# Attention with a diagonal correction: the correction moved to VectorE, the c sum and the small work of the second query half re-ordered

## The chip, the core and the metric

The kernel runs on one core of one Trainium2 chip. Its engines work side by side, each through its own list of instructions in order, and wait for one another on semaphores: PE (TensorE) multiplies matrices, DVE (VectorE), ACT (ScalarE) and POOL (GpSimd) work element by element, and SP (SyncE) issues the transfers. An instruction that waits holds back all that stands behind it on its own engine. The metric is the device time of the whole program in microseconds.

## What is computed

```
def _forward(x, W_qkv, b_qkv, W_vconv):
    q, k, v = jnp.split(x @ W_qkv + b_qkv, 3, axis=-1)
    scores = jnp.where(tril, jnp.einsum('bid,bjd->bij', q, k) / sqrt(d), -inf)
    A = softmax(scores)
    C = w0 * v_prev + w1 * v + w2 * v_next
    out = jnp.einsum('bij,bjc->bic', A, C)
    return out - diagonal(A)[:, :, None] * (w2 * v_next)
...
x = layernorm(x + _forward(x, ...))
h = gelu(x @ ternary(W1).T + b1)
x = layernorm(x + h @ ternary(W2).T + b2)
```

x has 8 batches of 1024 rows of 512 elements in float32. v_prev and v_next are v one row earlier and one row later. Of the attention output the diagonal's share is taken off: the weight that a row gives to itself, times w2 times the next row of v.

## The kernel before, in words

Each float32 product on PE is made of three products of rounded parts (a high part and the remainder, written by ACT as `..._hi` and by DVE as `..._lo`). The attention is written out for one batch in eight iterations `it` of 128 query rows; seven batches run in a loop and the last one is written out after it, since it also prepares the second stage. The second stage (16 chunks of 512 rows, from about 872 us on) is not touched.

PE's list of one batch. At `it` = 0 and `it` = 4 it makes four y tiles (12 matmuls each) that turn x into queries for half a batch. Every iteration makes a tile of v three rows of tiles ahead (`it` + 3), the scores of `it`, the transposes of the exponentials of `it` - 1, and the output tile ("av") of `it` - 2. After the eighth iteration come av(6), the transposes of tile 7, the first three v tiles of the next batch ("next"), and av(7). The y, v and av tiles take turns in two PSUM banks (`main_ps`), in the order that `bank_order` lists. PE may write a tile only when DVE has emptied the one before the last (`main_free` waits on `main_taken`): y(1,0) needs v(6) emptied, y(1,1) needs av(1), y(1,2) needs y(1,0), and so on.

What the other engines do for a tile:

- y: ACT writes the high part (line 607), DVE the remainder (`y_low`, line 759), which empties the bank.
- v: DVE adds the bias (`v_out`, line 770); SP shifts the rows by one into `v_prev` and `v_next`; POOL multiplies the three taps and adds two of them (`taps_of`, lines 698 to 706, four instructions of 128x512); DVE adds the third (`c_add`, line 807); ACT rounds it (`c_high`, line 653) and DVE takes the remainder (`c_low`, line 812). `c_sum` has two buffers, so POOL's taps of tile i + 1 wait until `c_low` of tile i - 1 is done.
- scores: DVE masks the diagonal block and takes the row maximum (`row_max`, lines 798 and 800), ACT the exponential (line 617), and DVE the reciprocal of the row sum and the diagonal's weight (`row_scales`, lines 775 to 781). The transposes are split like the rest (`probs_hi` on ACT, `probs_low` on DVE, line 790).
- the diagonal's share: ACT multiplies the tap of v_next by the negative weight in place (`scale_diag`, line 659), and POOL adds that to the rows of x (`rest`, line 714).
- av: DVE scales the output by the reciprocal and adds the rows (`residual`, line 820), takes mean and variance (lines 824 and 828); POOL makes the inverse deviation (`inv_std`), DVE a shift (`shift_of`, line 833), ACT the normalized rows (`normalize`, line 665), and SP stores them (line 419) and loads four tiles later rows into the same buffer (`load_rows`, line 412).

SP may shift v_next of tile i only when `rest` of tile i - 4 is done (`rest_ready`). At the end of a batch ACT and DVE split the next batch's x (`split_x`, lines 599 and 753) in four pieces; the first v tile of the next batch needs the first piece, the third one the second. In the last batch SP also loads the weights of the second stage (line 383, four pieces of 1 MB).

## Time and profile before

| | |
|---|---|
| time, median of 3 runs | 1821.1 us (1820.49 to 1821.99) |
| the profiled execution's own time | 1825.14 us |
| its span, first to last instruction | 1823.1 us |
| mean granted TensorE clock | 0.983 |
| busy in the span | PE 97%, DVE 60%, POOL 36%, ACT 28% |
| chain that ended last | PE 85%, DVE 5%, POOL 5% |

Times inside the trace are microseconds from the start of the span; a row of the timeline gives the start, the length, the engine, the line, and in brackets the idle time before it and what ended it.

### The profile page before, as it was taken

The page shows a single profiled execution, that of the slowest core. Times are in us where ns is not written, and L with a number is a line of the kernel's source. Part 1 is how long each engine was busy: PE and PEld are TensorE (multiplying, and loading weights), DVE is VectorE, ACT ScalarE, POOL GpSimd, SP SyncE. Part 2 cuts the span into 40 slices and gives each one's busy share as a digit, 9 for nine tenths or more (in the row PEclk, how much of TensorE's full clock was granted, in tenths as well). Part 3 has the DMA queues.
Part 4 walks back from the last instruction along what each step waited for, and adds up shares of the span by engine and source line. Part 5 has one row for each costly group of instructions (what it writes and reads, how often), then busy time and mean ns, then how long its engine had stood idle before and what let it go on. Part 6 is the DMA issues. An engine that isn't in the chain of part 4 may idle for free.

```text
span 1823.1 us, 23692 instructions
## 1 busy us (share of the span) xinstructions
PE 1764.3 (97%) x8018; PEld 1465.8 (80%) x8018; DVE 1093.7 (60%) x2124; ACT 517.4 (28%) x855; POOL 647.4 (36%) x647
## 2 busy tenths in 40 slices
PE   9999999999999999989799999999999999999998
PEld 6787887878788887778688888888888888888886
DVE  3576566566576566556894556555665556555554
ACT  2242423333242423346122222221222212222221
POOL 1657557464757556454201202111111202112020
PEclk9999999999999999989999999999999999999999
DMA  6324242412324242447413331233213331233201
GB/s 207 102 65 150 69 149 64 144 58 92 126 63 155 69 148 65 138 145 242 148 32 93 93 69 38 77 92 92 46 52 86 92 92 23 69 92 92 69 1 46
DMA packets 209774, 170.70 MB, mean 94 GB/s; under 512 B 138576, under 2 KB 140880, under 8 KB 209232
## 3 DMA queue, kind: packets, MB, share of 16 engines
q1 hardware_dynamic: 209744, 170.33, 32.1%
q8 instruction: 16, 0.26, 0.1%
q14 instruction: 14, 0.11, 0.0%
HBM read 87.44 MB, written 33.55 MB: 66 GB/s over the span
## 4 chain that ended last, share of the span: by engine, by line
PE 85%; DVE 5%; POOL 5%; issue 2%; DMA 1%; ACT 1%; SPq 0%; POOLq 0%; DVEq 0%; ACTq 0%
PE psum L464 32%; PE psum L1043 25%; PE psum L1029 25%; PE psum L500 1%; POOL v_next L703 1%; POOL c_sum L698 1%; POOL v_prev L706 1%; POOL v_prev L700 1%; PE psum L574 1%; DVE c_lo L812 1%; DVE c_sum L807 1%; POOL rows L714 1%; DVE diag_junk L776 1%; DVE rows L820 0%; DVE bn L824 0%
## 5 line engine op out<-in xcount | busy, mean ns | idle before, releaser
L1043 PE MATMUL psum<-w2t,hid_hi 128*128 128x512 f32 x1024 | 399.9, 391 | 9.2 <-DVE hid_lo L1139 9.2
L1029 PE MATMUL psum<-x1T_hi,weights 128*128 128x512 f32 x1024 | 399.1, 390 | 0.9 <-issue 0.9
L1043 PE MATMUL psum<-w2t,hid_lo 128*128 128x512 f32 x1024 | 399.9, 391 | 0.0
L1029 PE MATMUL psum<-x1T_lo,weights 128*128 128x512 f32 x1024 | 398.7, 389 | 0.0
L1078 ACT ACTIVATE hid<-psum,b_col 128x512 f32<-128x512 f32 x256 | 176.6, 690 | 734.9 <-PE psum L1029 716.7
L1137 DVE CAST hid_hi<-hid 128x512 fp32r<-128x512 f32 x256 | 123.5, 482 | 348.5 <-ACT hid L1078 346.6
L1043 PEld LDWEIGHTS psum<-w2t,hid_hi 128*128 128x128 f32 x1024 | 192.7, 188 | 50.5 <-issue 10.7
L1029 PEld LDWEIGHTS psum<-x1T_hi,weights 128*128 128x128 f32 x1024 | 192.7, 188 | 41.6 <-issue 1.3
L1043 PEld LDWEIGHTS psum<-w2t,hid_lo 128*128 128x128 f32 x1024 | 193.0, 188 | 40.2
L1029 PEld LDWEIGHTS psum<-x1T_lo,weights 128*128 128x128 f32 x1024 | 192.7, 188 | 40.0
L1139 DVE TENSOR_TENSOR hid_lo<-hid,hid_hi 128x512 fp32r<-128x512 f32 x256 | 203.5, 795 | 8.8
L1102 POOL TENSOR_TENSOR var_eps<-mean_var,pool_const 128x1 f32<-128x1 f32 x64 | 22.2, 346 | 522.9 <-DVE mean_var L1153 522.9
L464 PE MATMUL psum<-xT_hi,weights 128*128 128x512 f32 x512 | 174.6, 415 | 28.4 <-DVE yT_lo L759 24.1
L1098 POOL TENSOR_TENSOR stage<-stage,b_row 128x512 f32<-128x512 f32 x64 | 93.3, 1487 | 266.7 <-DMA stage<-x_scratch 266.7
L464 PE MATMUL psum<-weights,xT_hi 128*128 128x512 f32 x512 | 170.7, 400 | 5.3 <-DVE yT_lo L759 5.3
L714 POOL TENSOR_TENSOR rows<-rows,v_next 128x512 f32<-128x512 f32 x64 | 90.8, 1418 | 191.2 <-ACT v_next L659 185.5
L464 PEld LDWEIGHTS psum<-xT_hi,weights 128*128 128x128 f32 x512 | 103.3, 202 | 56.3 <-DVE yT_lo L759 27.5
L464 PE MATMUL psum<-xT_hi,yT_lo 128*128 128x512 f32 (+2 forms) x384 | 131.0, 341 | 0.0
L464 PE MATMUL psum<-xT_lo,yT_hi 128*128 128x512 f32 (+2 forms) x384 | 130.7, 340 | 0.0
L464 PE MATMUL psum<-xT_hi,yT_hi 128*128 128x512 f32 (+2 forms) x384 | 130.6, 340 | 0.0
L464 PEld LDWEIGHTS psum<-weights,xT_hi 128*128 128x128 f32 x512 | 98.4, 192 | 26.1 <-DVE yT_lo L759 5.7
L759 DVE SCALAR_TENSOR_TENSOR yT_lo<-psum,u_col,yT_hi 128x512 fp32r<-128x512 f32 x64 | 47.3, 748 | 117.0 <-ACT yT_hi L607 117.0
(90 smaller groups left out, 2759.7 us busy)
## 6 DMA issues: line engine op xcount, KB each, us to landing
rows<-x_in SPq DMA_DIRECT2D x64, 256.0 KB, 2.9
x_scratch<-rows SPq DMA_DIRECT2D x64, 256.0 KB, 2.1
stage<-x_scratch SPq DMA_DIRECT2D x16, 1024.0 KB, 5.5
x_rows<-x_scratch SPq DMA_DIRECT2D x15, 1024.0 KB, 6.8
x1T_raw<-x_blocks SPq DMA_DIRECT2D x240, 64.0 KB, 2.3
out<-stage SPq DMA_DIRECT2D x15, 1024.0 KB, 8.6
v_prev<-v SPq DMA_DIRECT2D x64, 224.0 KB, 2.6
v_next<-v SPq DMA_DIRECT2D x64, 224.0 KB, 2.5
```

Source lines behind the costliest of these rows:

```text
L464: mm = pe.matmul(dst, w, r, start=(n == 0), stop=(n == len(pairs) - 1))
L500: mm = pe.transpose(tr_ps[s][:, (j % 4) * P:(j % 4 + 1) * P], probs[:, i % 2, j * P:(j + 1) * P], identity[:])
L574: mm = pe.matmul(psum[:, e, :], wqT_raw[:, c, e * P:(e + 1) * P], wkT_raw[:, c, :], start=(c == 0), stop=(c == KD - 1))
L714: pool.tensor_tensor(rows[:, i % 4, :], rows[:, i % 4, :], v_next[:, i % 4, :], ALU.add).then_inc(rest_ready, 1)
L759: dve.scalar_tensor_tensor(out=yT_lo[:, e, :], in0=main_ps[s], scalar=u_col[:, e:e + 1], in1=yT_hi[:, e, :], op0=ALU.add, op1=ALU.subtract ...
L1029: mm = pe.matmul(main_ps[f % 2], w1t[:, d, f * P:(f + 1) * P], part[:, u, d, :], start=(d == 0 and part is x1T_hi), stop=(d == KD - 1 and ...
L1043: mm = pe.matmul(out_ps[t], part[:, f % 4, t * P:(t + 1) * P], w2t[:, f, :], start=(f == 0 and part is hid_hi), stop=(f == KF - 1 and part ...
L1078: act.activation(hid[:, f % 2, :], main_ps[f % 2], ACT.Gelu, bias=b1_col[:, f:f + 1]).then_inc(gelu_done[f % 2], 1)
L1098: pool.tensor_tensor(x1[:, u, t, :], x1[:, u, t, :], b2_row[:], ALU.add).then_inc(biased, 1)
L1102: pool.tensor_tensor(var_eps[:, t:t + 1], mean_var[:, t, 1:2], pool_const[:, 0:1], ALU.add).then_inc(var2_done, 1)
L1137: dve.tensor_copy(hid_hi[:, f % 4, :], hid[:, f % 2, :]).then_inc(hid_hi_done, 1)
L1139: dve.tensor_tensor(hid_lo[:, f % 4, :], hid[:, f % 2, :], hid_hi[:, f % 4, :], ALU.subtract).then_inc(hid_ready[f % 2], 1)
```

## The change

`rest` becomes one DVE instruction: `rows` + `v_next` x `neg_diag` in a scalar_tensor_tensor. ACT's `scale_diag` and POOL's `rest` go, and with them the semaphore between them. DVE's `c_add` of tile `it` stands at the end of iteration `it`; ACT's `c_high` and DVE's `c_low` of a tile stand in the iteration after. In iteration 4's y tiles (the code now places them at the end of iteration 3), DVE does `row_scales`, `c_low`, `rest` and `shift_of` between the four remainders, and ACT does `normalize` ahead of the fourth high part. In all other iterations `shift_of` moves behind `residual` and `rest`. Behind the loop DVE's list gains `c_low(7)` ahead of the x pieces and `rest(7)` between the x pieces and `residual(6)`; ACT's gains `c_high(7)` ahead of its x pieces. PE's and SP's lists do not change.

```diff
--- before.py
+++ after.py
@@ -296,7 +296,6 @@
         diag_done = sem("diag_done")
         coef_ready = sem("coef_ready")
         rows_loaded = sems("rows_loaded", 4)
-        diag_scaled = sem("diag_scaled")
         rest_ready = sem("rest_ready")
         bn_done = sem("bn_done")
         stats_ready = sem("stats_ready")
@@ -598,18 +597,21 @@
                 t = slice(c * XC, (c + 1) * XC)
                 act.copy(xT_hi[:, :, t], xT_raw[:, :, t]).then_inc(xhi_done, 1)
 
+            def y_high(b, h, e, last):
+                name = ("y", h, e)
+                wait_full(act, b, name, last)
+                act.activation(yT_hi[:, e, :], main_ps[main_use(name, last)[0]], ACT.Identity,
+                               bias=u_col[:, e:e + 1]).then_inc(yhi_done, 1)
+                if last:
+                    sum_abs(name)
+
             def batch(b, last):
                 for it in range(NT):
-                    if it % (NT // 2) == 0:
+                    if it == 0:
                         for e in range(KD):
-                            name = ("y", it // (NT // 2), e)
-                            wait_full(act, b, name, last)
-                            act.activation(yT_hi[:, e, :], main_ps[main_use(name, last)[0]], ACT.Identity,
-                                           bias=u_col[:, e:e + 1]).then_inc(yhi_done, 1)
-                            if last:
-                                sum_abs(name)
-                    c_high(b, it)
+                            y_high(b, 0, e, last)
                     if it >= 1:
+                        c_high(b, it - 1)
                         probs_hi(b, it - 1)
 
                     act.wait_ge(max_ready, b * NT + it + 1)
@@ -617,15 +619,19 @@
                     act.activation(probs[:, it % 2, 0:n], score_ps[it % 2][:, a:a + n], ACT.Exp,
                                    bias=neg_max[:, it:it + 1],
                                    accum_out=row_sum[:, it:it + 1]).then_inc(probs_ready, 1)
-                    if it >= 1:
-                        scale_diag(b, it - 1)
-                    if it >= 3:
-                        normalize(b, it - 3)
                     if last:
                         sum_abs(("exp", it))
+                    if it == NT // 2 - 1:
+
+                        for e in range(KD):
+                            if e == KD - 1:
+                                normalize(b, it - 3)
+                            y_high(b, 1, e, last)
+                    elif it >= 3:
+                        normalize(b, it - 3)
+                c_high(b, NT - 1)
                 if last:
                     probs_hi(b, NT - 1)
-                    scale_diag(b, NT - 1)
                     normalize(b, NT - 3)
 
                     for d in range(KD):
@@ -637,7 +643,6 @@
                     probs_hi(b, NT - 1)
                     for c in range(2, NXC):
                         split_x(b + 1, c)
-                    scale_diag(b, NT - 1)
                     normalize(b, NT - 3)
 
             def probs_hi(b, i):
@@ -651,13 +656,6 @@
 
                 act.wait_ge(c_summed, b * NT + i + 1)
                 act.copy(c_hi[:, i, :], c_sum[:, i % 2, :]).then_inc(chi_done, 1)
-
-            def scale_diag(b, i):
-
-                act.wait_ge(tap_step, b * (3 * NT) + 3 * i + 3)
-                act.wait_ge(coef_ready, b * NT + i + 1)
-                act.activation(v_next[:, i % 4, :], v_next[:, i % 4, :], ACT.Copy,
-                               scale=neg_diag[:, i:i + 1]).then_inc(diag_scaled, 1)
 
             def normalize(b, i):
 
@@ -706,14 +704,6 @@
                 pool.tensor_tensor(v_prev[:, i % 4, :], v_prev[:, i % 4, :], v_next[:, i % 4, :], ALU.add).then_inc(
                     tap_step, 1)
 
-            def rest(b, i):
-
-
-                pool.wait_ge(diag_scaled, b * NT + i + 1)
-                pool.wait_ge(rows_loaded[i % 4], (b * (NT // 4) + i // 4 + 1) * 16)
-                pool.tensor_tensor(rows[:, i % 4, :], rows[:, i % 4, :], v_next[:, i % 4, :], ALU.add).then_inc(
-                    rest_ready, 1)
-
             def inv_std(b, i):
                 pool.wait_ge(stats_ready, b * NT + i + 1)
                 pool.tensor_tensor(var_eps[:, i:i + 1], mean_var[:, i, 1:2], pool_const[:, 0:1], ALU.add).then_inc(
@@ -728,10 +718,7 @@
                         inv_std(b, it - 3)
                     if it + 1 < NT:
                         taps_of(b, it + 1)
-                    if it >= 1:
-                        rest(b, it - 1)
                 inv_std(b, NT - 3)
-                rest(b, NT - 1)
                 inv_std(b, NT - 2)
                 inv_std(b, NT - 1)
                 if not last:
@@ -812,6 +799,14 @@
                 dve.tensor_tensor(c_lo[:, i, :], c_sum[:, i % 2, :], c_hi[:, i, :], ALU.subtract).then_inc(
                     c_ready, 1)
 
+            def rest(b, i):
+
+                dve.wait_ge(rows_loaded[i % 4], (b * (NT // 4) + i // 4 + 1) * 16)
+                dve.wait_ge(tap_step, b * (3 * NT) + 3 * i + 3)
+                dve.wait_ge(coef_ready, b * NT + i + 1)
+                dve.scalar_tensor_tensor(out=rows[:, i % 4, :], in0=v_next[:, i % 4, :], scalar=neg_diag[:, i:i + 1],
+                                         in1=rows[:, i % 4, :], op0=ALU.mult, op1=ALU.add).then_inc(rest_ready, 1)
+
             def residual(b, i, last):
 
                 s, _ = main_use(("av", i), last)
@@ -839,30 +834,41 @@
                                   ALU.subtract, ALU.mult).then_inc(x1_last_ready, 1)
 
             def batch(b, last):
+                for e in range(KD):
+                    y_low(b, 0, e, last)
                 for it in range(NT):
-                    if it % (NT // 2) == 0:
-                        for e in range(KD):
-                            y_low(b, it // (NT // 2), e, last)
                     if it + LEAD < NT:
                         v_out(b, it + LEAD, ("v", it + LEAD), b, last)
-                    c_add(b, it)
                     row_max(b, it)
                     if it == NT // 2 - 1:
 
                         probs_low(b, it - 1)
                         residual(b, it - 2, last)
+                        y_low(b, 1, 0, last)
                         row_scales(b, it - 1)
-                    elif it >= 1:
-                        row_scales(b, it - 1)
-                        probs_low(b, it - 1)
-                    c_low(b, it)
-                    if it >= 3:
+                        c_low(b, it - 1)
+                        y_low(b, 1, 1, last)
+                        rest(b, it - 1)
+                        y_low(b, 1, 2, last)
                         shift_of(b, it - 3)
-                    if it >= 2 and it != NT // 2 - 1:
-                        residual(b, it - 2, last)
+                        y_low(b, 1, 3, last)
+                    else:
+                        if it >= 1:
+                            row_scales(b, it - 1)
+                            probs_low(b, it - 1)
+                            c_low(b, it - 1)
+                        if it >= 2:
+                            residual(b, it - 2, last)
+                        if it >= 1:
+                            rest(b, it - 1)
+                        if it >= 3:
+                            shift_of(b, it - 3)
+                    c_add(b, it)
                 row_scales(b, NT - 1)
                 shift_of(b, NT - 3)
                 if last:
+                    c_low(b, NT - 1)
+                    rest(b, NT - 1)
                     residual(b, NT - 2, last)
                     probs_low(b, NT - 1)
                     thresholds()
@@ -877,8 +883,10 @@
                     ternary(dve, 0, 2)
                     ternary(dve, 1, 0)
                 else:
+                    c_low(b, NT - 1)
                     for c in range(2):
                         split_x(b + 1, c)
+                    rest(b, NT - 1)
                     residual(b, NT - 2, last)
                     probs_low(b, NT - 1)
                     for i in range(LEAD):
```

How the instructions stand. First DVE around the y tiles of the second half, from the statistics of `residual(1)` on (yT_lo is a y remainder, diag_junk to neg_diag is `row_scales`), before:

```order
L824 BN_STATS bn<-rows 128x6
L827 MEMSET wait_cell 128x1
L828 BN_AGGR mean_var<-bn 128x2
L775 RECIPROCAL inv_sum<-row_sum 128x1
L776 ISA diag_junk,diag<-probs,identity 128x128
L776 ISA diag 128x1
L781 TENSOR_SCALAR neg_diag<-diag,inv_sum 128x1
L812 TENSOR_TENSOR c_lo<-c_sum,c_hi 128x512
L833 TENSOR_SCALAR shift_row<-mean_var,rstd 128x1
L758 REGISTER_ALU
L759 SCALAR_TENSOR_TENSOR yT_lo<-psum,u_col,yT_hi 128x512
```

In the change, the same place:

```order
L823 BN_AGGR mean_var<-bn 128x2
L745 REGISTER_ALU
L746 SCALAR_TENSOR_TENSOR yT_lo<-psum,u_col,yT_hi 128x512
L762 RECIPROCAL inv_sum<-row_sum 128x1
L763 ISA diag_junk,diag<-probs,identity 128x128
L763 ISA diag 128x1
L768 TENSOR_SCALAR neg_diag<-diag,inv_sum 128x1
L799 TENSOR_TENSOR c_lo<-c_sum,c_hi 128x512
L745 REGISTER_ALU
L746 SCALAR_TENSOR_TENSOR yT_lo<-psum,u_col,yT_hi 128x512
L807 SCALAR_TENSOR_TENSOR rows<-v_next,neg_diag,rows 128x512
```

The first y remainder now stands directly behind `residual(1)`, and the small work behind it.

Second, DVE at the end of a batch, from the end of iteration 7 to the first piece of the next batch's x (xT_lo), before:

```order
L828 BN_AGGR mean_var<-bn 128x2
L775 RECIPROCAL inv_sum<-row_sum 128x1
L776 ISA diag_junk,diag<-probs,identity 128x128
L776 ISA diag 128x1
L781 TENSOR_SCALAR neg_diag<-diag,inv_sum 128x1
L833 TENSOR_SCALAR shift_row<-mean_var,rstd 128x1
L751 ISA
L753 TENSOR_TENSOR xT_lo<-stage,xT_hi 128x4x256
```

In the change:

```order
L807 SCALAR_TENSOR_TENSOR rows<-v_next,neg_diag,rows 128x512
L828 TENSOR_SCALAR shift_row<-mean_var,rstd 128x1
L793 REGISTER_ALU
L794 TENSOR_TENSOR c_sum<-c_sum,v_prev 128x512
L762 RECIPROCAL inv_sum<-row_sum 128x1
L763 ISA diag_junk,diag<-probs,identity 128x128
L763 ISA diag 128x1
L768 TENSOR_SCALAR neg_diag<-diag,inv_sum 128x1
L828 TENSOR_SCALAR shift_row<-mean_var,rstd 128x1
L799 TENSOR_TENSOR c_lo<-c_sum,c_hi 128x512
L738 ISA
L740 TENSOR_TENSOR xT_lo<-stage,xT_hi 128x4x256
```

Three instructions of 128x512 (the rest of tile 6, the c sum of tile 7 and its remainder) now stand between the statistics of tile 5 and the next batch's x.

## Rows read from the trace of the kernel before

**Rows 1.** Waits view, PE: waited for, us in total, times, longest us

```profile
PE psum L464 <- DVE yT_lo L759: 29.4, 9, 5.3
...
PE psum L464 <- DVE rows L820: 4.3, 3, 2.0
PE psum L566 <- DVE pT_lo L790: 2.0, 1, 2.0
```

**Rows 2.** Timeline of PE: the four y tiles of the second half (batch 1, batch 3)

```profile
176.47 0.50 PE L464 MATMUL psum<-xT_hi,weights 128*128 128x512 f32 x1 [1.33 <-DVE rows L820]
...
366.89 0.27 PE L500 MATMUL psum<-identity,probs 128*128 128x128 f32 x1
...
379.97 0.39 PE L464 MATMUL psum<-xT_hi,weights 128*128 128x512 f32 x1
...
388.48 0.80 PE L464 MATMUL psum<-xT_hi,weights 128*128 128x512 f32 x1 [2.90 <-DVE yT_lo L759]
...
395.63 0.39 PE L464 MATMUL psum<-weights,xT_hi 128*128 128x512 f32 x1
```

**Rows 3.** Windows view, PE: stretch, us, PE busy (x), granted clock, DMA share, GB/s

```profile
176.50:179.50 3.00, 3.00 (x12) 1.00 0.30 87
388.50:391.80 3.30, 3.30 (x8) 0.50 0.46 155
...
804.90:808.20 3.30, 3.30 (x9) 0.50 0.27 79
```

**Rows 4.** Timelines of ACT and DVE ahead of batch 3's second-half y remainders

```profile
386.25 0.81 ACT L665 ACTIVATE rows<-rows,shift_row,rstd 128x512 f32<-128x512 f32 x1 [0.79 <-DVE shift_row L833]
...
387.67 1.41 DVE L759 SCALAR_TENSOR_TENSOR yT_lo<-psum,u_col,yT_hi 128x512 fp32r<-128x512 f32 x2 [1.45 <-ACT yT_hi L607]
```

**Rows 5.** Groups of instructions: lines 714 and 700 on POOL (busy, mean ns)

```profile
L714 POOL TENSOR_TENSOR rows<-rows,v_next 128x512 f32<-128x512 f32 x64 | 90.8, 1418 | 191.2 <-ACT v_next L659 185.5 <-DMA rows<-x_in 5.2
...
L700 POOL TENSOR_TENSOR v_prev<-v_prev,tap_row 128x512 f32<-128x512 f32 x64 | 84.2, 1316 | 0.0
```

**Rows 6.** Timeline of DVE while POOL runs, in the second stage

```profile
874.82 1.79 DVE L250 SCALAR_TENSOR_TENSOR w2t<-w_raw,thr,w_below 128x512 fp32r<-128x512 f32 x1
...
988.54 1.78 DVE L1125 TENSOR_TENSOR x1T_lo<-x1T_raw,x1T_hi 128x512 fp32r<-128x512 f32 x1
```

**Rows 7.** Timeline of DVE: iteration 1 of batch 0, iteration 2 of batch 3

```profile
55.29 0.28 DVE L798 TENSOR_TENSOR psum<-psum,mask 128x128 f32<-128x128 f32 x1
...
56.73 0.68 DVE L812 TENSOR_TENSOR c_lo<-c_sum,c_hi 128x512 fp32r<-128x512 f32 x1
...
372.34 0.28 DVE L798 TENSOR_TENSOR psum<-psum,mask 128x128 f32<-128x128 f32 x1
...
374.30 1.12 DVE L812 TENSOR_TENSOR c_lo<-c_sum,c_hi 128x512 fp32r<-128x512 f32 x1
375.34 0.74 DVE L820 SCALAR_TENSOR_TENSOR rows<-psum,inv_sum,rows 128x512 f32<-128x512 f32 x1
...
376.95 0.67 DVE L770 TENSOR_TENSOR v<-psum,bv_row 128x512 f32<-128x512 f32 x1
```

**Rows 8.** Timelines of DVE and PE at the end of batch 2

```profile
331.45 2.36 DVE L753 TENSOR_TENSOR xT_lo<-stage,xT_hi 128x1024 fp32r<-128x1024 f32 x2
...
333.92 0.48 PE L464 MATMUL psum<-weights,xT_hi 128*128 128x512 f32 x1
...
337.64 0.68 DVE L770 TENSOR_TENSOR v<-psum,bv_row 128x512 f32<-128x512 f32 x1
...
342.18 0.39 PE L464 MATMUL psum<-c_hi,pT_hi 128*128 128x512 f32 x1
```

**Rows 9.** Timelines of SP and POOL at the end of the last batch

```profile
842.24 2.34 SPq L383 DMA_DIRECT2D w_raw<-w1T_in  x4
...
859.18 0.34 SPq L412 DMA_DIRECT2D rows<-x_in  x1
...
862.55 1.26 POOL L714 TENSOR_TENSOR rows<-rows,v_next 128x512 f32<-128x512 f32 x1 [5.22 <-DMA rows<-x_in]
```

## The prediction

> **What bounds the kernel now.** I read the waits view of PE first, then PE's timeline, then the granted clock, then DVE's timeline at the places where PE waits.
>
> PE is idle for little in the attention stage, and nearly all of it waits for one thing [rows 1]: 29.4 us for y remainders (L759), 9 times, and 4.3 us for `residual` (L820), 3 times. The longest of the nine, 5.3 us, stands in the first half of the last batch; the other eight, 24.1 us, and the three others stand in the second-half y tiles, one place per batch. In batch 3 [rows 2] these four tiles run from 379.97 to 395.63, 15.66 us, with 2.90 us idle in the middle. A tile of 12 matmuls takes 2.75 us elsewhere: three of them fill 333.92 to 342.18 [rows 8]. Four would take 11.0, so 4.66 us are lost, 1.76 of them beyond the idle time. That part is the clock: behind the wait the granted clock is 0.50, 1.2 GHz, for 3.3 us [rows 3]. The reader is to see that the busy share hides this, and that it depends on the length of the wait: behind the idle 1.33 us of batch 1 [rows 2] the clock stayed at 1.00, 2.4 GHz, and behind the longest idle time before L820, 2.0 us [rows 1], it was 0.50 [rows 3].
>
> Why PE waits there: ACT normalizes a finished tile only when DVE's shift is there (386.25), and only then writes the y high parts; the remainders start at 387.67 [rows 4], while PE has wanted the bank since 385.6. DVE reaches the shift late because it works without a break through iterations 1 to 3.
>
> **The change, part by part.**
>
> *The y tiles of the second half.* Their first high part and remainder no longer stand behind `row_scales`, `c_low` and the shift. The first remainder waits for its own tile alone, 2.75 us after PE begins it, plus 0.69 on ACT and 0.74 on DVE (length of L820, an instruction of the same kind and size [rows 7]): 4.2 us, against the 5.5 us after which PE wants that bank. The small work between the remainders (some 0.6 + 0.7, then 0.75 to 1.8, then 0.2) fits beside a tile of 2.75. So the old loss goes: 24.1 + 4.3 = 28.4 us of idle time, and nine low-clock stretches (one per batch, two in the last) at 1.76 = 15.8 us. **Together -44.2 us.**
>
> *`rest` in one DVE instruction.* ACT and POOL each lose 64 instructions; POOL's took 1.42 us each [rows 5] and neither engine was what PE waited for, so their saving is worth nothing by itself. DVE gains 64 instructions of 0.74 us. But both large operands lie in SBUF, and for such instructions the trace shows another price [rows 6]: while POOL works, a scalar_tensor_tensor with two SBUF operands took 1.79 us, and a subtraction right behind another one 1.78 us. DVE stands until POOL's current instruction (1.3 us [rows 5]) ends, and DVE and POOL then take turns, so two such DVE instructions in a row wait for nearly a whole POOL instruction between them. I take 0.74 where POOL is idle and up to 1.8 where it works. The Trainium skill (GPSIMD Engine Reference, section 8, Key points) says that for elementwise work VectorE is about twice as fast as GpSimd. By that rule alone each `rest` would cost 0.71 us, half of 1.42, wherever it stands, and the next term would come out near zero; rows 6 say that it holds only where POOL rests.
>
> *New wait A: the bank for y(1,0).* y(1,0) needs v(6) taken out by DVE, whose list up to there has grown by `rest(0)`, `rest(1)` and a net `c_add`. In batch 3 the scores of tile 1 end at 366.9 [rows 2], DVE can mask them at 367.1, and PE wants v(6)'s bank at 379.97. From start to start, without POOL: mask to `c_low(0)` 1.44 (55.29 to 56.73 [rows 7]), `c_low` 0.6, `rest` 0.67, `c_add` 0.6, `v_out` 0.61, mask to `c_low(1)` 1.71 (1.96 in the row, 0.25 of it behind POOL), `c_low` 0.6, `residual` 1.61 (375.34 to 376.95), `rest` 0.67, `c_add` 0.6, `v_out` 0.69: 9.8 us, to 376.9. Now POOL: its taps of tile 2 start when `c_low(0)` ends, those of tile 3 when `c_low(1)` ends, four instructions of 1.3 each time. Laid beside DVE's list, they hold up `c_add(1)` by 1.1 (right behind `rest(0)`), the diagonal's weight of tile 1 by 0.9, `c_low(1)` by 0.5, `rest(1)` by 0.9 and `c_add(2)` by 1.1 (right behind `rest(1)`): 4.5 us, to 381.4. PE waits 1.4 us. Ends: none of the five waits, no loss (three microseconds in hand); all five wait fully, 5.8 us, and PE waits 2.7. I take 1.4, as it comes from the order in which the two lists meet. At that length the clock stays up, by the nearest row (1.33). **8 batches x 1.4 = +11.2 us.**
>
> *New waits B and C: the end of a batch.* The first v tile of the next batch needs its first piece of x. DVE's two pieces took 2.36 us from 331.45 [rows 8], so the first was there at 332.67 and PE wanted it at 333.92: 1.25 us in hand. The change puts `rest(6)` 0.67, `c_add(7)` 0.6 and `c_low(7)` 0.7 ahead of it, 1.97 us (POOL has done its taps by then), and ACT's pieces wait for the same `c_add`. B = 0.7. The third v tile needs the first one taken out, which ended at 338.32; PE wants it two tiles behind 333.92, at 339.4, 1.1 in hand. Ahead of that stand 1.97 and `rest(7)` 0.67, less the 0.7 by which PE is late already: C = 0.8. Ends: nothing, if c_add(7) slides into time in which DVE stands; twice as much, if POOL's small instructions hold up two of them. **7 x 1.5 = +10.5 us.**
>
> *New wait D: the last batch.* There `rest(7)` stands ahead of `residual(6)` and `probs_low(7)`, and PE waits for the latter before it transposes the second stage's first chunk (2.0 us [rows 1], to 862.5). `rest(7)` needs the rows of tile 7. They were there at 862.5, and POOL waited 5.2 us for them at no cost [rows 9], as nobody stood behind it. Now 0.67 + 1.61 + 1.25 (the two pieces of `probs_low`) follow: +3.5 us. And the rows come later: the load (859.18) is issued 17 us after the weight loads (842.24) [rows 9], since the store that frees its buffer queues behind those 4 MB; the weight loads stand behind a chain of a load, a store and the shift of tile 2, and that shift moves behind `residual(3)` 1.61 and `rest(4)` up to 1.8 with its wait. Of those 3.4 to 4 us I take 2.9, as the store had to wait for other transfers anyway. **+6.4 us**, ends 3.5 and 8.
>
> *The rest.* The later iterations gain one `rest` each, and DVE stood 1.4 to 2.9 us per iteration there; the maximum of tile 5 and 6 comes up to 1.6 us later, but PE needs its exponential only after the next scores (4 us and more). Cover gone, `c_add` waiting for POOL would be late next. SP waits for `rest` before shifting v_next at the same points as before, within 2 us. I cost these at nothing. The second stage is the same.
>
> Sum: 1825.1 (profiled execution's own time) - 44.2 + 11.2 + 10.5 + 6.4 = 1809.0. The median shown, 1821.1, is 4.0 lower: **1805 us**.
>
> **The rivals.**
>
> *A vanishes* (0.15). For it: the lists of POOL and DVE may meet otherwise, one turn of 1.3 us less brings `v_out(6)` in time. Against: `c_add` directly behind `rest` meets POOL every time. 1805 - 11 = 1794 us. The skill's rule above would lead here.
>
> *B, C and D stay hidden* (0.15). For it: 1.1 to 1.25 us in hand. Against: each added instruction is in DVE's list ahead of the piece that PE needs. 1805 - 10.5 - 2.9 = 1792 us.
>
> *A grows and takes the clock down* (0.13), the slower side. One mechanism, at y(1,0): v(6)'s taking out comes 2 us or more after PE wants it, as against 1.4, and the clock falls as it did after 2.0. Price: up to 1.3 more idle and 1.76 of clock, 8 x 3.06 = 24.5, 1829 us. It decides at one more POOL turn ahead of `v_out(6)`. For it: the bound of 2.7. Against: a turn is only met where the row of POOL's work is unbroken.
>
> *The change gives back as much as it wins* (0.12): B and C twice as long, D at its end, some batches with a low clock: 1805 + 10.5 + 1.6 + 3 = 1820 us.
>
> **How the numbers follow.** My forecast has 0.45, its own range 1798 to 1814. Two cases of 0.15 lie at 1792 to 1794, so the range goes down to 1788 and leaves out only that both come together. Upward it takes in the fourth rival and ends at 1822; most of the third lies outside. A measurement of this kernel tells some 0.2%, 3.6 us, from no change. Faster by more (below 1817.5): 0.45 + 0.15 + 0.15 + 0.02 = 0.77. Within: 0.10. Slower: 0.13.
>
> **What would show it.** Right: no wait for y remainders in the second half except the last batch's 5.3 us in the first; in its place a wait for a v tile (`v_out`) of 1 to 2 us before y(1,0) in each batch; a wait for xT_lo below 1 us and one for `v_out` below 1 us at each batch's end; a wait for pT_lo of some 8 us in the last batch; the clock at 1.00 through the second halves; DVE's new instruction at 0.75 to 1.8. Wrong: y remainders late again, a low clock behind A, or rows of tile 7 that arrive in time.

## The result, and the profile after

The changed kernel took 1810.28 us (median of 4 runs, 1809.17 to 1811.80), the kernel before beside it 1821.55 us (1820.49 to 1825.37): a ratio of 0.9933, 95% interval 0.9917 to 0.9949, 11.3 us faster. The forecast was 1805 us, 16 us faster, in a range of 1788 to 1822. The profiled execution of the changed kernel took 1809.55 us, with a span of 1807.8.

First PE's waits, which answer to [rows 1] (waited for, us in total, times, longest us):

```profile
PE psum L463 <- DVE v L757: 15.7, 15, 1.5
...
PE psum L463 <- DVE yT_lo L746: 8.0, 1, 8.0
PE psum L565 <- DVE pT_lo L777: 7.0, 1, 7.0
...
PE psum L463 <- DVE xT_lo L740: 3.7, 7, 0.5
```

The nine waits for y remainders are one, in the first half of the last batch, and it grew from 5.3 to 8.0 us. The eight of the second half are gone. In their place stand 15 waits for a v tile (`v_out`): eight of some 1.4 us before y(1,0), which is A, and seven of some 0.6, which is C. Seven of 0.5 for xT_lo are B, the one for pT_lo is D.

PE's timeline at the second half of batch 3, which answers to [rows 2]:

```profile
366.67 0.49 PE L499 MATMUL psum<-identity,probs 128*128 128x128 f32 x3
366.92 0.48 PE L463 MATMUL psum<-c_hi,pT_hi 128*128 128x512 f32 x1
...
369.96 0.47 PE L463 MATMUL psum<-xT_hi,weights 128*128 128x512 f32 x1 [1.40 <-DVE v L757]
...
380.96 0.39 PE L463 MATMUL psum<-weights,xT_hi 128*128 128x512 f32 x1
```

The four y tiles now fill 369.96 to 380.96, 11.0 us, where they took 15.66 [rows 2]. Ahead of them PE stands. The six matmuls from 366.92 to y(1,0) take 3.04 us; they take 1.47 where nothing waits (in y_alone, below). So a wait of 1.40 us costs 1.57 there, and 0.12 more in the y tile behind it: 1.69. The 0.17 lies in how idle time is shown: the record of such a matmul is 0.39 us long, while in an unbroken row the next one starts 0.23 us behind it, so the first 0.16 us or so of every pause are not counted as idle.

The clock around that place, and behind the two long waits of the last batch (windows view: stretch, us, busy time of PE, PEld, DVE, ACT and POOL, granted clock, DMA share, GB/s), answers to [rows 3]:

```profile
370.00:372.00 2.00, 2.00 (x9) 1.66 (x10) 1.93 (x5) 1.02 (x3) 1.04 (x3) 1.00 0.42 122
373.00:382.00 9.00, 9.00 (x41) 7.45 (x40) 5.20 (x11) 3.58 (x5) 6.10 (x6) 1.00 0.09 29
...
756.80:766.80 10.00, 6.01 (x17) 4.85 (x18) 1.98 (x3) 5.41 (x10) 0.00 (x0) 0.52 0.14 59
841.90:852.10 10.20, 6.21 (x24) 5.67 (x25) 9.07 (x19) 3.63 (x5) 0.74 (x2) 0.52 0.68 234
```

Behind A the clock is 1.00, 2.4 GHz. From the first y tile to the second stage it falls to 1.2 GHz only at the waits of 8.0 and 7.0 us.

How A comes about, in DVE's timeline of batch 3, from tile 0's rest to the taking out of v(6) (the step sum of the prediction, instruction by instruction):

```profile
357.57 0.74 DVE L807 SCALAR_TENSOR_TENSOR rows<-v_next,neg_diag,rows 128x512 f32<-128x512 f32 x1
358.23 1.78 DVE L794 TENSOR_TENSOR c_sum<-c_sum,v_prev 128x512 f32<-128x512 f32 x1
...
361.39 1.17 DVE L763 CUSTOM_DVE_ANT_0 diag_junk<-probs,identity 128x128 f32<-128x128 f32 x1
...
363.14 1.19 DVE L799 TENSOR_TENSOR c_lo<-c_sum,c_hi 128x512 fp32r<-128x512 f32 x1
...
365.87 1.65 DVE L807 SCALAR_TENSOR_TENSOR rows<-v_next,neg_diag,rows 128x512 f32<-128x512 f32 x1
367.44 1.77 DVE L794 TENSOR_TENSOR c_sum<-c_sum,v_prev 128x512 f32<-128x512 f32 x1
369.13 0.68 DVE L757 TENSOR_TENSOR v<-psum,bv_row 128x512 f32<-128x512 f32 x1
```

and POOL's, of the same stretch:

```profile
365.67 1.30 POOL L698 TENSOR_TENSOR v_prev<-v_prev,tap_row 128x512 f32<-128x512 f32 x1
366.92 1.74 POOL L701 TENSOR_TENSOR v_next<-v_next,tap_row 128x512 f32<-128x512 f32 x1
```

The five instructions that the prediction named are the long ones: 1.78, 1.17, 1.19, 1.65 and 1.77 us, against 0.68, 0.27, 0.68, 0.74 and 0.68 for the same instructions where POOL rests. Together they are 4.5 us longer, as forecast. The lengths fit engines that take turns: the instruction of 365.87 ends some 0.6 us behind the end of POOL's (366.97), and POOL's next one takes 1.74, not 1.30. The Trainium skill has the rule for this pair of engines (SBUF — State Buffer, Who interferes with whom): a DVE instruction with two inputs in SBUF contends with a GpSimd instruction that reads SBUF. The trace agrees: the fused instruction has a median of 1.62 us here (durations in ns min/median/max), and 0.75 where POOL hardly works (below).

```profile
L807 DVE SCALAR_TENSOR_TENSOR rows<-v_next,neg_diag,rows x64: 742/1622/1786, 53.4 to 842.3; 128x512 f32<-128x512 f32 x64
```

The batch's end (PE, end of batch 2), which answers to [rows 8]:

```profile
319.80 1.03 PE L499 MATMUL psum<-identity,probs 128*128 128x128 f32 x8
321.36 0.50 PE L463 MATMUL psum<-weights,xT_hi 128*128 128x512 f32 x1 [0.53 <-DVE xT_lo L740]
327.75 0.49 PE L463 MATMUL psum<-weights,xT_hi 128*128 128x512 f32 x1 [0.63 <-DVE v L757]
330.60 0.39 PE L463 MATMUL psum<-c_hi,pT_hi 128*128 128x512 f32 x1
```

The three v tiles fill 321.36 to 330.60, 9.24 us where they filled 8.26 [rows 8], and the transposes ahead of them 1.56 where they took 0.79. The waits show 1.16 us; the stretch is 1.75 us longer.

The last batch, which answers to [rows 9]: SP's load of tile 7's rows, DVE, and PE at the first transposes of the second stage:

```profile
839.04 0.34 SPq L411 DMA_DIRECT2D rows<-x_in  x1
```

```profile
842.26 0.75 DVE L807 SCALAR_TENSOR_TENSOR rows<-v_next,neg_diag,rows 128x512 f32<-128x512 f32 x1 [4.46 <-DMA rows<-x_in]
```

```profile
845.89 2.36 PE L565 MATMUL psum<-identity,stage 128*128 128x128 f32 x10 [6.95 <-DVE pT_lo L777]
...
856.96 0.47 PE L1037 MATMUL psum<-x1T_hi,weights 128*128 128x512 f32 x1 [0.89 <-issue]
```

DVE waits 4.46 us for the rows, and the residual and the low part of tile 7's weights, for which PE stands, come behind that. The second stage begins at 856.96; before it began at 872.38. So what the two profiled executions differ by (15.4 us to this point) lies in the attention stage. Stretch by stretch, from the starts of the matmuls in PE's timeline:

| stretch of the attention stage | before, us | after, us | difference | forecast |
|---|---|---|---|---|
| second half: tile 2's transposes to the end of the 4th y tile, 8 batches | 147.3 | 114.3 | -33.0 | -44.2 + 11.2 |
| batch's end: tile 7's transposes to the first y tile, 7 batches | 101.4 | 113.7 | +12.3 | +10.5 |
| last batch, first y tile to tile 2's transposes | 38.6 | 41.6 | +3.0 | 0 |
| last batch, end of the y tiles to the second stage | 53.3 | 59.5 | +6.2 | +6.4 |
| kernel's start to the first y tile | 35.7 | 31.9 | -3.8 | (-4.0) |

The last line is not the change. The profiled execution of the kernel before had a low clock in its first v tile (first row, of before; second row, the same place after), which accounts for the 4 us by which it stood above the median:

```profile
25.20:30.20 5.00, 5.00 (x13) 3.94 (x14) 3.97 (x6) 1.82 (x2) 0.00 (x0) 0.52 0.14 50
```

```profile
23.60:28.60 5.00, 5.00 (x24) 4.14 (x24) 5.00 (x9) 2.65 (x4) 0.00 (x0) 1.00 0.13 47
```

Without it the change is worth 11.5 us in the profiles, as in the medians (11.3).

### The profile page after: what moved, and what is told of

It reads as the page before. It is cut to its first block, busy times and chain, and to the rows that moved or that the text cites. A ratio compares the mean times of both kernels' runs of the same rounds, so it can differ in the third digit from the quotient of the medians.

```text
span 1807.8 us, 23522 instructions
## 1 busy us (share of the span) xinstructions
PE 1751.7 (97%) x8018; PEld 1454.3 (80%) x8018; DVE 1163.4 (64%) x2188; ACT 475.6 (26%) x791; POOL 567.3 (31%) x583
## 4 chain that ended last, share of the span: by engine, by line
PE 82%; DVE 10%; issue 4%; DMA 2%; ACT 1%; SPq 0%; DVEq 0%; POOL 0%; POOLq 0%
PE psum L463 30%; PE psum L1051 25%; PE psum L1037 25%; DVE c_sum L794 1%; DVE rows L815 1%; DVE bn L819 1%; PE psum L499 1%; PE psum L573 1%; DMA x_scratch<-rows 1%; DVE rows L807 1%; DVE v L757 1%; DVE c_lo L799 1%; DVE diag_junk L763 1%; DVE neg_max L787 1%; DVE xT_lo L740 0%
## 5 line engine op out<-in xcount | busy, mean ns | idle before, releaser
L463 PE MATMUL psum<-xT_hi,weights 128*128 128x512 f32 x512 | 161.5, 391 | 11.2 <-DVE v L757 11.2
L696 POOL TENSOR_TENSOR c_sum<-v,tap_row 128x512 f32<-128x512 f32 x64 | 86.2, 1346 | 239.8 <-DVE c_lo L799 208.6
L463 PEld LDWEIGHTS psum<-xT_hi,weights 128*128 128x128 f32 x512 | 96.1, 188 | 34.9 <-issue 14.5
L463 PE MATMUL psum<-c_hi,pT_hi 128*128 128x512 f32 x288 | 117.3, 407 | 0.0
```

The costliest lines, as they stand in the source:

```text
L463: mm = pe.matmul(dst, w, r, start=(n == 0), stop=(n == len(pairs) - 1))
L696: pool.tensor_tensor(c_sum[:, i % 2, :], v[:, i % 4, :], tap_row[:, 1, :], ALU.mult).then_inc(scaled_v, 1)
```

## The experiments

My theory was that the interleaved y remainders bring all of the gain, that A is DVE and POOL taking turns, that B, C and D are the added instructions' places in DVE's list, and that the fused instruction brings nothing of its own. Times below are medians, beside 1810.28 us for the changed kernel; ratios are to the kernel before, run beside each.

**One part alone (y_alone).** In the kernel before, with the rest left on ACT and POOL:

```diff
                         residual(b, it - 2, last)
+                        y_low(b, 1, 0, last)
                         row_scales(b, it - 1)
-                    elif it >= 1:
...
+                        y_low(b, 1, 1, last)
+                        c_low(b, it)
+                        y_low(b, 1, 2, last)
+                        shift_of(b, it - 3)
+                        y_low(b, 1, 3, last)
```

> The kernel before with one part of the change alone: the four y remainders of the second half placed among the small work of iteration 3 (and ACT's high parts likewise). The diagonal's share stays on ACT and POOL, the c sum stays at the iteration's start. Theory (all of the gain is this part, the other two parts only cost): the eight second-half waits and their low clock go, nothing takes their place; no wait for v_out before y(1,0) above 0.3 us, none for xT_lo or v_out at a batch's end, pT_lo stays at 2 us in the last batch: 1821.5 - 44 = 1777 us (1772 to 1783). Rival (the y tiles profit only because the fused instruction takes POOL's 64 additions and ACT's 64 scalings out of their way): shift or c_low of tile 3 waits for POOL among the y tiles, a wait for yT_lo of 1 to 3 us stays in each batch, 1800 to 1812 us.

Measured: 1783.5 us (1778.13 to 1787.88), ratio 0.9803 [0.9780, 0.9826]. PE's waits:

```profile
PE psum L464 <- DVE yT_lo L770: 5.0, 1, 5.0
...
PE psum L464 <- DVE rows L831: 2.1, 2, 1.5
```

The theory holds: 38 us faster with no fused instruction, 27 us faster than the whole change. The second-half stretch takes 12.60 us in six batches (13.52 in the first and 14.36 in the last, where PE waits for a `residual`), the batch's end 14.49 as before. One expectation missed: PE's wait ahead of the second stage did not stay at 2 us, it became 4.1, and what ended it was the load of the chunk (`stage<-x_scratch`). The median is 6 us above the forecast. The four runs spread by nearly 10 us; the profiled one is the fastest, and what sets the others apart stays open.

**The other parts alone (fused_alone).** The changed kernel with the four y tiles' work back at the start of iteration 4:

```diff
-                for e in range(KD):
-                    y_low(b, 0, e, last)
                 for it in range(NT):
+                    if it % (NT // 2) == 0:
+                        for e in range(KD):
+                            y_low(b, it // (NT // 2), e, last)
...
-                        y_low(b, 1, 0, last)
                         row_scales(b, it - 1)
```

> The changed kernel without the interleaving: the four high parts and remainders of the second half stand together at the start of iteration 4 again, the fused instruction on DVE and the c sum at the iteration's end stay. Theory (the parts add up: the interleaving brings some 40 us, the other two parts cost A + B + C + D): the second-half waits for yT_lo are back at 2.5 to 4 us in each batch with a low clock behind them, and A 1.4, B 0.5, C 0.6 and D 7 stand beside them: 1821.5 + 11.4 + 8.1 + 5 = 1846 us (1840 to 1856). Rival (freeing ACT and POOL is worth something by itself, as the shift comes earlier without POOL's addition): y waits below 1.5 us, 1815 to 1830 us.

Measured: 1821.17 us (1820.65 to 1823.14, 10 runs), ratio 0.9996 [0.9984, 1.0007]. My expectation was 25 us too high: the parts do not add up. PE's timeline in batch 3, then ACT's:

```profile
376.19 0.47 PE L463 MATMUL psum<-xT_hi,weights 128*128 128x512 f32 x1 [1.40 <-DVE v L751]
...
383.29 0.50 PE L463 MATMUL psum<-xT_hi,weights 128*128 128x512 f32 x1 [1.38 <-DVE yT_lo L740]
```

```profile
381.04 0.82 ACT L657 ACTIVATE rows<-rows,shift_row,rstd 128x512 f32<-128x512 f32 x1 [3.25 <-DVE shift_row L822]
```

From DVE's mask of tile 2 (366.77 here, 372.34 in [rows 7]) to the normalization behind the shift it is 14.3 us here and 13.9 before [rows 4]: DVE's list is hardly longer. But PE begins y(1,0) 9.4 us behind that mask, and before it began 7.6 behind it [rows 2], because A stands in between. So the y remainder is 1.38 us late and no longer 2.90, and the clock at both places stays up (windows view of this run):

```profile
383.00:386.00 3.00, 2.71 (x12) 2.25 (x13) 0.89 (x2) 0.00 (x1) 2.92 (x3) 1.00 0.27 96
```

Two waits of 1.4 us cost less than one of 2.9 with its low clock: the second-half stretch takes 15.96 us, against 17.1 to 21.0 before and 14.29 with the interleaving. That gives back what B, C, D and the last batch's first half cost. The run keeps the fused instruction and the moved c sum together; the two were not run apart. The rival had the time and the y waits right (below 1.5 us), but not for its reason: the shift does not come earlier in DVE's list.

**POOL nearly idle (taps_short).** The same edit in three of the four tap instructions:

```diff
-                pool.tensor_tensor(v_next[:, i % 4, :], v_next[:, i % 4, :], tap_row[:, 2, :], ALU.mult).then_inc(
+                pool.tensor_tensor(v_next[:, i % 4, 0:1], v_next[:, i % 4, 0:1], tap_row[:, 2, 0:1], ALU.mult).then_inc(
```

> The changed kernel, in which three of POOL's four tap instructions per tile work on one column in place of 512 (the conv taps of the output are left out but for that column), so that POOL hardly works while DVE does. Theory (wait A, 1.4 us before y(1,0) in each batch, comes from DVE and POOL taking turns): rest 0.74 us and c_add 0.68 us in nearly all tiles, DVE done with v(6) some 3 us before PE wants the bank, A gone in all 8 batches; B (0.53) and C (0.63) stay to 0.1 us, as POOL rests there in the changed kernel too: 1810.3 - 11.4 = 1799 us (1796 to 1802). Rival (A is the plain length of DVE's list): rest and c_add shrink, but A stays above 0.7 us. Second rival (B and C too come from POOL): they fall below 0.2 us, 1791 us.

Measured: 1795.09 us (1793.65 to 1798.80), ratio 0.9856 [0.9840, 0.9872]. The fused instruction (line 807) and the c sum (line 794) on DVE, durations in ns min/median/max:

```profile
L807 DVE SCALAR_TENSOR_TENSOR rows<-v_next,neg_diag,rows x64: 742/752/754, 57.4 to 832.4; 128x512 f32<-128x512 f32 x64
```

```profile
L794 DVE TENSOR_TENSOR c_sum<-c_sum,v_prev x64: 679/684/1789, 51.7 to 825.5; 128x512 f32<-128x512 f32 x64
```

```profile
PE psum L463 <- DVE v L757: 4.6, 7, 0.7
...
PE psum L463 <- DVE xT_lo L740: 3.7, 7, 0.5
```

A is gone in all eight batches, B and C are untouched: A is contention, B and C are length of the list. The medians differ by 15 us, more than the expected 11.4: the second-half stretch falls from 14.29 to 12.60 us, 1.69 per batch and 13.5 in all, and the last batch gives another 1.5 in the profiles. The fused instruction's 0.75 us is half of the 1.42 that POOL took for its addition [rows 5]. That is the rule weighed in the prediction (the Trainium skill, GPSIMD Engine Reference, section 8, Key points): the trace agrees where POOL rests, and not in the changed kernel, where POOL works beside most of the 64 and their mean was 1.31 us.

**A's remedy (rest1_late).**

```diff
-                        if it >= 1:
+                        if it >= 1 and it != 2:
                             rest(b, it - 1)
...
                     if it == NT // 2 - 1:
+                        rest(b, it - 2)
                         probs_low(b, it - 1)
                         residual(b, it - 2, last)
```

> The changed kernel with the diagonal's share of tile 1 moved behind the taking out of v(6) and the row maximum of tile 3. Theory (each instruction ahead of v(6) costs its own length and its turn with POOL): v(6) is out some 1.65 us earlier, A falls from 1.4 to below 0.2 us in each batch, and the moved instruction costs nothing where it stands now, as DVE has 0.9 us idle ahead of the first y remainder and PE wants that bank 1.4 us later still: 1810.3 - 10.5 = 1800 us (1797 to 1803). Rival (POOL's turns only move: the c sum of tile 2 then meets the same POOL instruction and ends at the same time): A falls by less than 0.8 us, 1804 to 1808 us. Second rival: the first y remainder becomes late, a wait for yT_lo of 0.5 us or more per batch, 1804 or more.

Measured: 1802.36 us (1799.76 to 1805.25), ratio 0.9904 [0.9884, 0.9924]. PE's waits:

```profile
PE psum L463 <- DVE v L757: 4.9, 8, 0.7
...
PE psum L463 <- DVE rows L815: 3.7, 8, 0.5
```

A is gone as expected, and the moved instruction was not free: `residual` of tile 1 stands behind it now, and y(1,1) waits 0.45 us per batch for the bank which that residual reads. I had named two things that could become late and missed this one. The second-half stretch falls from 14.29 to 13.39 us.

**B and C (tail_late).** ACT's c high part likewise behind its first two pieces:

```diff
-                    c_low(b, NT - 1)
                     for c in range(2):
                         split_x(b + 1, c)
-                    rest(b, NT - 1)
+                    c_low(b, NT - 1)
                     residual(b, NT - 2, last)
...
                         v_out(b + 1, i, ("next", i), b, last)
+                    rest(b, NT - 1)
                     residual(b, NT - 1, last)
```

> The changed kernel with the batch's end reordered in the first seven batches: the high and low part of c sum 7 behind the first two pieces of x, and the diagonal's share of tile 7 behind the three v tiles, just ahead of the residual that needs it. Theory (B 0.53 and C 0.63 come from these instructions standing ahead of the pieces): B gone, C below 0.15 us, A as before 1.4, pT_lo in the last batch as before 7.0: 1810.3 - 8 = 1802 us (1799.5 to 1805). Rival (the pieces of x are limited by ACT's conversion or by the load of x): B stays above 0.4 us, less than 3 us gained. Second rival: probs_low of tile 7 or c_low of tile 7 becomes late for the last weighted sum, a new wait of 0.5 us or more there.

Measured: 1804.73 us (1802.78 to 1808.25), ratio 0.9916 [0.9898, 0.9935]. B is gone, C is not (PE, end of batch 2):

```profile
325.67 0.49 PE L463 MATMUL psum<-weights,xT_hi 128*128 128x512 f32 x1 [0.60 <-DVE v L758]
```

PE starts its v tiles earlier without B and so asks for the first bank earlier, and DVE gained little: it stood 0.51 us for ACT's piece of x, where it had stood 0.26. The batch's end is 15.67 us, 0.6 shorter in place of 1.2. No idle time is shown for B any more, but the first v tile still starts 1.04 us behind the transposes, where it was 0.79 in the kernel before.

**D (rest7_late).**

```diff
-                    rest(b, NT - 1)
                     residual(b, NT - 2, last)
...
                     ternary(dve, 0, 1)
+                    rest(b, NT - 1)
                     residual(b, NT - 1, last)
```

> The changed kernel with, in the last batch alone, the diagonal's share of tile 7 moved from before the residual of tile 6 to just before the residual of tile 7. Theory (D is the load of tile 7's rows, which DVE waits for at that place): the wait for pT_lo falls from 7.0 to 1 to 2.5 us, and the low clock behind it gets shorter: 1810.3 - 6 = 1804.5 us (1802 to 1807). Rival (the transposes of the first chunk are held by its load, or by thresholds' sums, next): a wait of 4 us or more stays there under another name, 1808 to 1810 us.

Measured: 1805.87 us (1803.62 to 1807.96), ratio 0.9916 [0.9886, 0.9947]. The time is near the theory's, the wait is the rival's:

```profile
840.96 3.15 PE L565 MATMUL psum<-identity,stage 128*128 128x128 f32 x16 [4.54 <-DMA stage<-x_scratch]
```

With the rows out of the way PE waits for the load of the chunk itself, 4.5 us in place of 7.0. That load had been behind the same wait unseen: in the changed kernel it landed 11.9 us after its issue, at 841.6, 2.7 us after PE had first wanted the chunk (845.89 less 6.95). That the time is near the theory's is in part luck. The profiled execution gained 6.0 us up to the second stage, of which 3.5 at the place of the edit and 2.4 in the first half of the last batch, where the edit changes nothing.

**The wait that was not forecast (sums_later).** ACT's first four sums of |w1| behind the first exponentials:

```diff
-SUM_AT = {("y", 0, 1): (0,), ("y", 0, 2): (1,), ("y", 0, 3): (2, 3), ("exp", 2): (4,), ("exp", 3): (5,),
+SUM_AT = {("exp", 0): (0, 1), ("exp", 1): (2, 3), ("exp", 2): (4,), ("exp", 3): (5,),
```

> The changed kernel, in which the last batch's first four sums of |w1| on ACT stand behind the first two exponentials and not among the first-half y tiles. Theory (the 8.0 us for yT_lo in the first half of the last batch is ACT waiting for the load of w1 that it issued its sum for): the wait is gone, and with it the 10 us of low clock: 1810.3 - 8.0 - 2.8 = 1799.5 us (1797 to 1803). Rival (the sums only move: the second exponential or a high part of tile 0 waits for the load now): a wait of 2 to 5 us for probs, pT_hi or c_hi within the next 10 us, 1803 to 1808 us.

Measured: 1799.01 us (1795.85 to 1801.16), ratio 0.9879 [0.9849, 0.9909]. The changed kernel has this in ACT's timeline, and the run no wait for yT_lo at all and a clock of 1.00 at the place (windows view):

```profile
758.23 1.06 ACT L672 ACTIVATE stage<-stage 128x1024 f32<-128x1024 f32 x1 [10.24 <-DMA stage<-w1T_in]
```

```profile
756.80:766.80 10.00, 10.00 (x55) 8.88 (x54) 7.53 (x18) 7.12 (x17) 3.83 (x3) 1.00 0.77 260
```

**All four moves (all_moves), and the interleaving alone with the later sums (y_sums).** all_moves takes the four edits above, with the residual of tile 1 ahead of tile 2's low part and the first v tile taken out ahead of the third piece of x; y_sums is y_alone with the edit of sums_later.

> The changed kernel with four moves together: the diagonal's share of tile 1 behind v(6), with the residual of tile 1 ahead of the low part of tile 2's weights, as that residual became late by 0.45 us when the share alone was moved; the batch's end reordered, with the first v tile taken out ahead of the third piece of x, as C stayed at 0.6 us when only the c parts and the share were moved; the share of tile 7 late in the last batch; the sums later. Theory (the four waits are independent and each has the cause named): A, B, C below 0.2 us, no yT_lo wait above 0.5 us, pT_lo 1 to 2.5 us: 1810.3 - 11 - 8 - 6 - 10.8 = 1774.5 us (1770 to 1782). Rival (moved instructions meet POOL elsewhere, and a new wait of some 0.5 us per batch takes the place of each): 1783 to 1793 us.

> The kernel before with the interleaved y remainders and the later first sums, the diagonal's share still on ACT and POOL and the c sum at the iteration's start. Theory (the fused instruction and the moved c sum bring nothing of their own: once no wait is left on PE's path, both ways take the same time): the 5.0 us for yT_lo in the last batch gone, no wait above 0.3 us per batch, 1821.5 - 48 = 1773 us (1769 to 1779), within 4 us of the four moves' version. Rival (taking work off POOL and ACT is worth something once the waits are gone): 4 us or more slower than the four moves' version.

> The version with the four moves, in five rounds beside the one that keeps the diagonal's share on ACT and POOL. Theory: 1775 us (1772 to 1779), not told apart from it. Rival: 4 us or more faster than it.

Measured: all_moves 1775.5 us (1773.26 to 1780.53), ratio 0.9751 [0.9717, 0.9785]. Run beside each other, all_moves_again took 1776.39 us (1771.91 to 1777.89), ratio 0.9749 [0.9733, 0.9765], and y_sums 1774.1 us (1769.87 to 1777.19), ratio 0.9741 [0.9724, 0.9759]. What is left of the four waits in all_moves (the wait for v is at the kernel's start):

```profile
PE psum L565 <- DMA stage<-x_scratch: 2.7, 1, 2.7
PE psum L463 <- DVE rows L816: 1.6, 8, 0.3
PE psum L463 <- DVE v L758: 1.2, 1, 1.2
```

Taking the four causes away together brings 35 us, the forecast 36. And the two versions are not told apart. Neither is quite free of waits: against 12.60 us per second half and 14.49 per batch's end, y_sums loses 5.6 us in its first and last batch (PE waits 2.7 us for a `residual` in the last, with the clock down behind it), and all_moves_again 0.5 and 0.3 us per batch, 6.6 in all. These leftovers differ by 1 us, so with its waits mostly cured the fused instruction shows no gain. Either is 45 to 47 us faster than the kernel before and 34 to 36 faster than the change.

## Why the prediction was right, and where a term was off

- **The old loss goes, A comes: -44.2 + 11.2.** The stretch gave -33.0, the sum of the two. Against the 12.60 us that it takes without a wait, the old loss was 46.5 and A 13.5; both terms were 2.3 too small, and that they cancel is luck. A's idle time was right to 0.05 us (1.39 to 1.45 shown), with the clock up as forecast. In A, what was missed is that a wait costs more than the idle time that the profile shows, 1.69 for 1.40.
- **B and C: +10.5.** The mechanism was right, the size not: 0.53 and 0.63 us of idle time (forecast 0.7 and 0.8), yet +1.75 us per batch and +12.3 in all, for the same reason as in A.
- **D: +6.4.** 6.2 measured, but by luck: two errors offset each other. The rows of tile 7 came 3.3 us after PE wanted the transposes (842.26 against 838.94) and before 2.1 after (862.55 [rows 9] against 862.46 less 2.01), so they came 1.2 later, where the term had 2.9. The work behind them took 3.6, as forecast (3.5). The wait was thus 7.0 us, some 8 forecast, and the other 1.2 us go with a longer low clock behind it, which the term had left out: 0.50 to 0.56 for 6.2 us, where it was 0.55 for 3.5 before. Not seen: the load of the chunk, 4.3 us ahead of the transposes and 2.7 behind PE's wish.
- **"I cost these at nothing": the step that failed.** The wait in the first half of the last batch was taken to stay at 5.3 us. It became 8.0, and the stretch 3.0 us longer. PE waits there for y parts that stand behind ACT's first sum, and that sum waits for a load of w1 (the 10.24 us in sums_later above). SP issued this load 4.4 us after the first y high part begins before, and 5.3 after. Its list runs almost without a break from the first shift of the last batch's first v tile to this load, 16.6 us in both kernels, and DVE takes that tile out 0.9 us later against PE, behind the instructions added to its list: what makes C has a second price here. From issue to ACT's first sum it took 6.5 and 8.3 us. Why the second grew is open: it was 6.5 to 8.3 in the six profiled kernels with the share on DVE and the sums at their place, 6.5 and 6.1 in the kernel before and y_alone, and no run changes that load alone.
- **The profiled execution 4.0 above the median.** This held, and the low clock at the start accounts for it; the profiled execution of taps_short has the same low clock there (0.50) and lies 3.7 us above its median. The miss of 5.3 us in the time is thus 1.8 of B and C, 3.0 of the first half, -0.2 of D, and 0.7 by which the changed kernel's profiled execution lies below its median.
- **The rivals.** "A vanishes" needed POOL's work gone (taps_short). "B, C and D hidden" and "A grows and takes the clock down" did not come: 1.45 us was the longest of A. Nor did "gives back as much as it wins": B and C were 12.3 us and not 21, and no second half had a low clock. What no rival said is that the other two parts of the change bring nothing, and that the first without them would have been worth 38 us.

## What to carry to other kernels

Test the parts of a change apart: here one part gained 38 us, the other two nothing, and together they gained 11, as the waits that they bring fall where the first had made room. Moving work from a slow engine that nobody waits for to a fast one cost time here, as the fast one is in the bound engine's chain: by its plain length where the slow one rested (B, C), and by taking turns at memory where it worked (A). A wait is priced by the stretch around it, from start to start, and by whether the clock falls behind it, not by its idle time alone.

## What the runs showed of the hardware that I had not expected

- Two idle times of 1.40 and 1.38 us, 7 us apart, left TensorE at 2.4 GHz in all eight batches of fused_alone, where one of 2.90 [rows 2] had put it to 1.2 GHz [rows 3]: the sum of the idle time is nearly the same, and the second-half stretch is 1.2 to 5.0 us shorter.
- An idle time of 1.40 us on PE made the stretch 1.69 us longer with the clock at 1.00 throughout, and the two of 0.53 and 0.63 us made theirs 1.75 longer. For A, 0.17 of the 0.29 is time in which the record of the last matmul ahead of the pause still runs, and 0.12 a slower start of the tile behind it.
